# Attention and experts: the row of softmax shifts by a block transpose on VectorE and one DMA from ScalarE

### What is the reference?

```python
xn = layernorm(x)
# attention
xq = einsum('btd,hrd->bthr', xn, Q)
xk = einsum('bud,hrd->buhr', xn, K)
scores = einsum('bthr,buhr->bthu', xq, xk) / sqrt(128)
attn = softmax(scores, axis=3)
a = einsum('bthu,bud,hde->bte', attn, xn, VO)
# experts: top-1 gate, capacity, relu(x w1 + b1) w2 + b2, scaled by the gate
out = x + a + ffn(xn, wg, w1, b1, w2, b2)
```

### What was edited?

`negmax` becomes a 128x128 tile in which the four reductions fill columns 0, 32, 64 and 96. One VectorE instruction transposes its 32x32 blocks into `shift_rows`; partitions 0, 32, 64 and 96 then each hold 128 shifts. ScalarE waits for it and issues one DMA of those four partitions into row 0 of `q_ml`, between the scaled output copies and the second half's exponentials. The shifts arrive in the order (g j i) instead of (j g i), so the queries are read in that order from `q_hh` by the score matmul, the low queries are written in it, and `o` is put back in natural order by the copy to `o_sb`. The two identity matmuls and the two row copies are gone. The fourth maximum matmul moves ahead of the second half of the scores, the transfer into `k_1h` moves one step later, and some one-time loads change place.

```diff
-        negmax = [sb(f"negmax{i}", [P, 2, 33], fp32r) for i in range(2)]
+        negmax = sb("negmax", [P, P])
+        shift_rows = sb("shift_rows", [P, P])
...
+        def from_natural(ap):
+            return ap.rearrange("p (j g i) -> p g j i", j=NT, g=4)
+        def from_blocked(ap):
+            return ap.rearrange("p (g j i) -> p g j i", j=NT, g=4)
...
 # SyncE
+                if k % 2 == 0 and Step(quad, k - 1).real() and a3.real():
+                    lay_out_keys_again(Step(quad, k + 2), 0, a3)
+                    lay_out_keys_again(a3, 1, a3)
...
-                        lay_out_keys_again(a3, 0, a4)
-                        lay_out_keys_again(a4, 1, a4)
...
 # ScalarE
-                    act.activation(o_sb[s2.par][:, :], values_bank(s2)[:, :], ACT.Copy).then_inc(o_ok, 1)
+                    act.activation(from_natural(o_sb[s2.par][:, :]), from_blocked(values_bank(s2)[:, :]), ACT.Copy).then_inc(o_ok, 1)
...
                 if s2.real():
                     normalise(1)
+                if s1.real():
+                    act.wait_ge(row_ok, s1.n + 1)
+                    act.dma_start(q_ml[s1.slot][0:1, :].rearrange("o (g i) -> o g i", g=NT).bitcast(fp32),
+                                  shift_rows[0:P:32, :]).then_inc(shift_in[s1.par], 16)
                 if s.real():
                     exponentials(1)
                     high_part(1)
-                if s1.real():
-                    act.wait_ge(shift_made, s1.n + 1)
-                    act.activation(q_ml[s1.slot][0:1, 0:T // 2], M[1][0:1, 0:T // 2], ACT.Copy).then_inc(shift_ok, 1)
...
 # VectorE
+                        dve.tensor_reduce(negmax[:, j * 32:j * 32 + 1], M[j % 2], AX.X, ALU.max, negate=True).then_inc(max_ok, 1)
...
                 if s1.real():
-                    maxima(range(2, NT))
+                    maxima(1)
+
+                    dve.wait_ge(max_ok, s1.n * NT + NT)
+                    if s.real():
+                        dve.wait_ge(shift_in[s.par], (s.quad * 2 + s.slot // 2 + 1) * 16)
+                    dve.transpose(shift_rows[:, :], negmax[:, :]).then_inc(row_ok, 1)
                 if s.real():
                     low_part(0)
-                if s1.real():
-                    dve.wait_ge(shift_made, s1.n + 1)
-                    dve.tensor_copy(q_ml[s1.slot][0:1, T // 2:T], M[1][32:33, 0:T // 2]).then_inc(shift_rest_ok, 1)
...
 # TensorE
-                        pe.matmul(o, k_hl[s.slot][:, key], q_hh[s.slot][:, :], start=True, stop=False)
+                        pe.matmul(o, k_hl[s.slot][:, key], from_natural(q_hh[s.slot][:, :]), start=True, stop=False)
...
-                    pe.wait_ge(shift_ok, s.n + 1)
-                    pe.wait_ge(shift_rest_ok, s.n + 1)
+                    pe.wait_ge(shift_in[s.par], (s.quad * 2 + s.slot // 2 + 1) * 16)
...
                 if s1.real():
-                    maxima(range(2, 3))
+                    maxima(1)
                 if s.real():
                     scores(1)
-                if s1.real():
-                    maxima(range(3, NT))
                 if before.real() and s.real():
                     values(0)
-                if s1.real():
-                    pe.wait_ge(max_ok, s1.n * NT + NT)
-                    for i in range(2):
-                        last = pe.matmul(M[1][0:33, i * P:(i + 1) * P], negmax[s1.par][:, i, :], ident_r[:, :], start=True, stop=True)
-                    last.then_inc(shift_made, 1)
```

More of the change, by code:

```diff
@@ L133, in attention_and_experts @@
         ident = sb("ident", [P, P])
-        ident_r = sb("ident_r", [P, P], fp32r)
         upto = sb("upto", [P, P], bf16)
@@ L143, in attention_and_experts @@
         SC = [bank("SC0", 2), bank("SC1", 2)]
-        M = [bank("M0"), bank("M1")]
+        Mboth = bank("M", 2)
+        M = [Mboth[:, 0:512], Mboth[:, 512:1024]]
         OUT = [bank("OUT0"), bank("OUT1")]
@@ L230, in attention_and_experts @@
         max_ok = sem("max_ok")
-        shift_made = sem("shift_made")
-        shift_ok = sem("shift_ok")
-        shift_rest_ok = sem("shift_rest_ok")
+        shift_in = [sem(f"shift_in{i}") for i in range(2)]
+        row_ok = sem("row_ok")
+        half_made = sem("half_made")
         scores_made = sem("scores_made")
@@ L421, in expert_io @@
                         load_w2(e + 1, 1 - q)
-            for k in range(-4, 1):
+            for k in range(-4, 2):
+                one(0, k)
+            load_w1(0)
+            sp.wait_ge(w_ok, 4)
+            for k in range(2, 4):
                 one(0, k)
@@ L429, in _ @@
                          zeros[:, :].unsqueeze(1).to_broadcast([P, SLOTS // P, D])).then_inc(zero_ok, 16)
-            one(0, 1)
             sp.dma_start(b1_raw, b1.rearrange("e (n f) -> (e n) f", f=P)).then_inc(bias_in, 16)
             sp.dma_start(b2_sb[:, :, :], b2.rearrange("(o e) m -> o e m", o=1).to_broadcast([P, E, D])).then_inc(bias_in, 16)
-            load_w1(0)
             for q in range(2):
                 load_w2(q, q)
-            sp.wait_ge(w_ok, 4)
-            for k in range(2, 4):
-                one(0, k)
             with sp.Fori(1, EXPERTS_AT - 1) as quad:
@@ L463, in _ @@
                 one(QUADS - 2, k)
+            one(QUADS - 1, 0)
             for b in range(B):
@@ L495, in _ @@
                 pool.memset(k_1h[i][0:R, :].bitcast(fp32), 0.0).then_inc(pad_ok, 1)
-            for i in range(2):
-                pool.memset(negmax[i][:, :, :].bitcast(fp32), 0.0).then_inc(pad_ok, 1)
-            pool.wait_ge(pad_ok, 10)
+            pool.memset(negmax[:, :], 0.0).then_inc(pad_ok, 1)
+            pool.wait_ge(pad_ok, 9)
             for i in range(4):
@@ L515, in load_tokens @@
                     if b > 0 and half == 0:
-                        pool.wait_ge(shift_made, b * H + 2)
+                        pool.wait_ge(half_made, b * H)
                     elif b > 0:
@@ L693, in one @@
                     high_part(1)
-                if s1.real():
-                    act.wait_ge(shift_made, s1.n + 1)
-                    if not s1.at_least(4):
-                        act.wait_ge(pad_ok, 14)
-                    act.activation(q_ml[s1.slot][0:1, 0:T // 2], M[1][0:1, 0:T // 2], ACT.Copy).then_inc(shift_ok, 1)
                 if a4.real():
@@ L806, in _ @@
             link(last)
-            dve.wait_ge(const_ok, 1)
-            dve.tensor_copy(ident_r[:, :], ident[:, :]).then_inc(const_ok, 1)
             def one(quad, k):
@@ L812, in one, with maxima @@
                 s2, s1, a4 = Step(quad, k - 2), Step(quad, k + 1), Step(quad, k + 4)
-                def maxima(tiles):
-                    for j in tiles:
+                def maxima(half):
+                    for j in range(half * 2, half * 2 + 2):
                         dve.wait_ge(m_made, s1.n * NT + j + 1)
-                        if j == 0 and not s1.at_least(2):
-                            dve.wait_ge(pad_ok, 10)
+                        if j == 0 and not s1.at_least(1):
+                            dve.wait_ge(pad_ok, 9)
                         elif j == 0:
-                            dve.wait_ge(shift_made, s1.n - 1)
-                        dve.tensor_reduce(negmax[s1.par][:, j % 2, j // 2 * 32:j // 2 * 32 + 1], M[j % 2][:, :], AX.X, ALU.max,
-                                          negate=True).then_inc(max_ok, 1)
+                            dve.wait_ge(row_ok, s1.n)
+                        dve.tensor_reduce(negmax[:, j * 32:j * 32 + 1], M[j % 2], AX.X, ALU.max, negate=True).then_inc(max_ok, 1)
                 def low_part(half):
@@ L840, in one @@
                 if s1.real():
-                    maxima(range(0, 2))
+                    maxima(0)
                 if s2.real():
@@ L845, in one @@
                 if s1.real():
-                    maxima(range(2, NT))
+                    maxima(1)
+                    dve.wait_ge(max_ok, s1.n * NT + NT)
+                    if s.real():
+                        dve.wait_ge(shift_in[s.par], (s.quad * 2 + s.slot // 2 + 1) * 16)
+                    if not s1.at_least(4):
+                        dve.wait_ge(pad_ok, 13)
+                    dve.transpose(shift_rows[:, :], negmax[:, :]).then_inc(row_ok, 1)
                 if s.real():
                     low_part(0)
-                if s1.real():
-                    dve.wait_ge(shift_made, s1.n + 1)
-                    if not s1.at_least(4):
-                        dve.wait_ge(pad_ok, 14)
-                    dve.tensor_copy(q_ml[s1.slot][0:1, T // 2:T], M[1][32:33, 0:T // 2]).then_inc(shift_rest_ok, 1)
                 if s2.real():
@@ L864, in one @@
                     laid_out(dve, quad, k, (k_hl_in, 32) if k % 2 else (q_ml_in, 16))
-                    dve.tensor_tensor(lo_part(a4), proj_bank(a4)[:, :], hi_part(a4).bitcast(fp32),
-                                      ALU.subtract).then_inc(lo_ok, 1)
+                    made, hi, lo = proj_bank(a4)[:, :], hi_part(a4).bitcast(fp32), lo_part(a4)
+                    if k % 2 == 0:
```

(25 more changed lines are left out.)

### What does the profiler show before the change?

The page is one execution under the profiler, slowest core; times in us unless marked ns, Lnnn a source line. Parts: engine busy times, 40 slices in busy tenths (PEclk is TensorE's granted clock), DMA queues, the critical chain, the costliest instruction groups (busy, mean ns, idle before and its releaser), DMA issues.

```text
span 556.4 us, 10988 instructions
## 1 busy us (share of the span) xinstructions
PE 529.7 (95%) x2761; PEld 438.3 (79%) x2761; DVE 473.7 (85%) x830; ACT 411.3 (74%) x746; POOL 95.2 (17%) x114
## 2 busy tenths in 40 slices
PE   3389999999999999999999999999999999999996
PEld 3277888878988888888888888888888888888884
DVE  6677999996647999999999999999999999999983
ACT  2556888882216888888888888888888888888885
POOL 6243873002214833000000020000000110000000
PEclk9688999999999999999999999999999999999999
DMA  9967865564554665555555565555555655555600
GB/s 247 202 172 193 201 167 142 127 146 109 150 151 120 170 176 123 132 132 132 132 120 122 121 158 120 122 132 132 132 129 120 163 122 123 121 122 132 155 17 19
DMA packets 63861, 76.59 MB, mean 138 GB/s; under 512 B 8896, under 2 KB 36576, under 8 KB 63840
## 3 DMA queue, kind: packets, MB, share of 16 engines
q1 hardware_dynamic: 59584, 70.05, 53.4%
q0 software_dynamic: 1664, 4.20, 2.4%
q10 hardware_dynamic: 2592, 2.10, 1.5%
HBM read 11.29 MB, written 4.72 MB: 29 GB/s over the span
## 4 chain that ended last, share of the span: by engine, by line
PE 92%; DVE 3%; DMA 2%; ACTq 1%; issue 1%; ACT 1%; SPq 0%
PE M L1012 11%; PE SC L1025 11%; PE OUT L1040 11%; PE OUT L1039 11%; PE SC L1026 10%; PE OUT L1041 10%; PE OUT L1069 10%; PE OUT L1100 3%; PE OUT L1101 3%; PE OUT L1102 3%; PE OUT L1166 2%; PE M L1166 2%; PE M L1085 1%; DMA k_hl<-lo_made 1%; PE SC L1155 1%; PE SC L1157 1%
## 5 line engine op out<-in xcount | busy, mean ns | idle before, releaser
L821 DVE TENSOR_REDUCE negmax<-M 128x1 fp32r<-128x512 f32 x256 | 170.2, 685 | 37.4 <-PE M L1012 33.8
L666 ACT ACTIVATE probs<-SC 128x1024 f32<-128x1024 f32 x128 | 133.5, 1043 | 69.8 <-PE SC L1026 69.8
L830 DVE TENSOR_TENSOR p_lo<-probs,p_hi 128x1024 fp32r<-128x1024 f32 x128 | 155.2, 1213 | 2.0 <-ACT p_hi L675 1.9
L675 ACT ACTIVATE p_hi<-SC 128x1024 fp32r<-128x1024 f32 x128 | 134.1, 1048 | 0.0
L1012 PE MATMUL M<-k_hl,q_hh 128*128 128x512 f32 x256 | 98.3, 426 | 9.4 <-DMA k_hl<-lo_made 7.6
L1025 PE MATMUL SC<-q_hh,k_hl 128*128 128x512 f32 x256 | 101.6, 397 | 0.0
L1026 PE MATMUL SC<-q_ml,k_1h 128*128 128x512 f32 x256 | 101.3, 396 | 0.0
L1040 PE MATMUL OUT<-p_hi,xa_cur 128*128 128x512 f32 x252 | 100.1, 397 | 0.0
L1039 PE MATMUL OUT<-p_hi,xa_cur 128*128 128x512 f32 x252 | 99.7, 396 | 0.0
L1041 PE MATMUL OUT<-p_lo,xa_cur 128*128 128x512 f32 x252 | 99.4, 394 | 0.0
L659 ACT ACTIVATE y_sb<-OUT,rden 128x128 f32<-128x128 f32 x256 | 80.5, 375 | 2.7 <-DVE rden L837 2.5
(11 more groups left out here) (169 smaller groups left out, 590.0 us busy)
## 6 DMA issues: line engine op xcount, KB each, us to landing
q_hh<-hi_made SPq DMA_DIRECT2D x124, 128.0 KB, 2.3
k_hl<-hi_made SPq DMA_DIRECT2D x62, 128.0 KB, 2.2
k_hl<-lo_made SPq DMA_DIRECT2D x62, 128.0 KB, 2.4
q_ml<-lo_made SPq DMA_DIRECT2D x62, 128.0 KB, 2.4
k_1h<-hi_made SPq DMA_DIRECT2D x62, 128.0 KB, 2.4
w_cur<-W SPq DMA_DIRECT2D x60, 128.0 KB, 2.0
w_cur<-in_L_ffn_w SPq DMA_DIRECT2D x16, 256.0 KB, 3.0
xa_cur<-xa POOLq DMA_DIRECT2D x8, 256.0 KB, 2.6
```

The costliest lines, as they stand in the source:

```text
L666: act.activation(probs[half][:, :], SC[half][:, :], ACT.Exp, scale=SCALE)
L675: act.activation(p_hi[s.par][:, half * 2:half * 2 + 2, :].rearrange("p n t -> p (n t)"), SC[half][:, :], ACT.Exp, scale=SCALE).then_inc(p_ ...
L821: dve.tensor_reduce(negmax[s1.par][:, j % 2, j // 2 * 32:j // 2 * 32 + 1], M[j % 2][:, :], AX.X, ALU.max, negate=True).then_inc(max_ok, 1)
L830: dve.tensor_tensor(lo, probs[half][:, :], hi.bitcast(fp32), ALU.subtract).then_inc(p_lo_ok, 1)
```

### How long did it take before?

| | before |
|---|---|
| time, median of 3 | 557.93 us (557.86 to 558.64) |
| profiled execution: time / span | 558.25 us / 556.4 us |
| TensorE busy, matmuls | 529.7 us, 95% |
| VectorE busy | 473.7 us, 85% |
| ScalarE busy | 411.3 us, 74% |
| chain that ended last: TensorE's share | 92% |
| 256 reductions for the maxima (VectorE) | 685 ns each |
| 128 low parts of the probabilities (VectorE) | 1213 ns each |
| reciprocals, two a step (VectorE) | 164 ns each |
| low part of a projection (VectorE) | 691 ns each |
| q_ml row copies: VectorE / ScalarE | 416 / 357 ns each |
| DMA of q_ml, issue to landing, median | 2.4 us |

### What happened to the run time?

New time over old: 1.0372, so slower.

The changed kernel takes 579.25 us (median, 577.54 to 581.30) against 558.28 us before: ratio 1.0372, 95% interval 1.0332 to 1.0412. The sign was forecast; the time lies 2.25 us above the range, and the loss is 21 us where 8.6 us were forecast.

What follows compares the result with a forecast made beforehand. TensorE was taken to bound the kernel at 7.31 us a step; a ring of 7.48 us would replace it, and 57 steps at +0.17 us give +9 us: 566.5 us, range 547 to 577.

Steps and rivals of the forecast that it cites:

- The sign: Whole kernel: slower than before the change, given a chance of 0.56, against 0.36 for faster and 0.08 for within 0.2%.
- TensorE is freed of 0.17 us a step by the loss of two small matmuls: TensorE, each step: 0.63 us pass where two full matmuls need 0.46, so 0.17 us freed, about 10 us over 57 steps.
- The issue holds ScalarE up and closes a ring: VectorE and ScalarE, each step: the row's DMA issue (0.37 us) precedes the second exponential; the loop sums to 7.48 us.
- The counter-argument: ScalarE's sequencer runs ahead during the scaled copies, the loop stays at 7.1 us, giving 548 us; faster had chance 0.36.
- The fourth maximum matmul, which must wait for the second reduction, as the place where a late ring stops TensorE: TensorE, ahead of the scores: this matmul waits for VectorE's second reduction, so lateness there stops TensorE directly; no separate size.
- The row's landing fits into the step, and the permuted layouts cost nothing: Each step: the row DMA's landing, some 2.3 us, fits into the rest of the step; permuted layouts count as nothing.
- Transfers moved on SyncE ... I count as nothing: SyncE's queue: the moved transfers were given a cost of nothing.

### Why was the prediction right in sign and too small in size?

**The main cause.** The changed kernel took 579.25 us and the one before 558.28. ScalarE's issue of the row's DMA, placed ahead of the second half's exponential, costs 16.9 us, most of it in the steady steps at 0.31 us each: with the wait and the issue moved behind that exponential and nothing else changed, the kernel took 562.31 us. SyncE's new order of the one-time transfers costs 7.7 us: with the old order alone put back it took 571.57 us. With both it took 554.25 us (ratio to the kernel before 0.9938, interval 0.9919 to 0.9957). So the kernel is 0.6% faster than before the change once both are out of the way.

**TensorE is freed of 0.17 us a step by the loss of two small matmuls: right in the main.** With the issue behind the exponential two steady steps took 14.38 us against 14.64 before, 0.13 us a step, which is three quarters of it. No run took out the two matmuls alone.

**The issue holds ScalarE up and closes a ring: right as a mechanism; that its length came out right is in part luck.** The ring of one step runs from the four reductions for the maxima through the transpose (VectorE), the issue and the second half's exponential and `p_hi` (ScalarE) to the low parts (VectorE), behind which the next step's reductions stand. The prediction added up 7.48 us for it. The changed kernel's steady steps take 7.70 and 7.30 us in turn, 7.50 in the mean, against 7.32 before. One turn of its trace, from one step's first reduction (402.09) to the next one's (409.47), is made up so; the turn behind it took 7.61 us:

| part of the ring | added up, us | in the trace, us |
|---|---|---|
| four reductions with the reciprocals between them | 3.0 | 2.64 |
| transpose, to the start of the issue | 0.25 | 0.35 |
| issue, to the start of the exponential | 0.37 | 0.67 |
| exponential and `p_hi` of the second half | 1.96 | 1.98 |
| low part of the probabilities | 1.2 | 1.14 |
| low part of the projection | 0.7 | 0.60 |
| sum | 7.48 | 7.38 |

The issue's term was too small by 0.30 us: 0.51 us for the issue itself, where the shortest kind in SyncE's queue had been taken (its issues for `q_ml` took 0.60 us in the median), and 0.16 us from its end to the exponential. The transpose took 0.31 us and not 0.25. The reductions and the two low parts were too large by about as much, since each starts before the one ahead of it has ended. That these errors nearly cancel is luck. The total was also rounded down: 57 steps at 0.17 us are 9.7 us and not 9, and the forecast had 8.6; the steps from the 12th to the 59th copy into `o_sb` (ScalarE makes one such copy in each step) lost 9.8 us.

The counter-argument, that ScalarE's sequencer runs ahead during the scaled copies and hides the issue, was half true. In the turn shown the issue began at 405.08, 0.04 us behind the transpose, while the copies ran until 405.54; but it ended at 405.59 and the exponential began at 405.75. ScalarE stood idle 0.22 us in this turn and 0.44 us in the next, and moving the issue gave back 0.31 us a step, not the whole 0.51.

The issue's part was then tested in both directions. With the issue alone moved behind the exponential and the wait for the transpose left ahead of it, the kernel took 563.93 us; with a second issue of the same kind ahead of the first it took 609.18 us, in steps of 8.0 us, 0.50 us more each for 0.53 us more of issue. The Trainium skill, Perfetto Trace Analysis, section DMA Instruction — HWDGE (DVE, Sync), says that a sequencer is free for its next instruction only at the end of the profiled issue; the trace agrees, since the exponential started 0.16 us behind the issue's end.

**The fourth maximum matmul, which must wait for the second reduction, as the place where a late ring stops TensorE: right, as the place and not as the cause.** In the changed kernel the load of its weights waits 0.41 us in one step for that reduction and 0.24 us in the next. With this matmul put back behind the second half of the scores the kernel took 607.76 us: the fourth reduction, the transpose and the issue all came later, and the steps grew to 7.91 and 8.02 us. With the issue ahead of the exponential, the early place was needed.

**The row's landing fits into the step, and the permuted layouts cost nothing: right.** With the same layouts and the row issued at the same point of the step (4.49 us into it; 4.50 in the changed kernel), moving the exponential ahead of it let the steps fall to 7.19 us in the mean, so neither held TensorE up in the steps of 7.50 us. The copy into `o_sb` takes 599 ns after and 600 before.

**"Transfers moved on SyncE ... I count as nothing": this step failed.** The term stood at nothing without a reason, and it measured 7.7 us. With the old order alone put back the kernel took 571.57 us, which lies inside the range forecast (547 to 577). At the start the new order puts the zero fill, both biases and two expert weights ahead of the `k_1h` transfers of heads 6 and 7, counted from 0. The queue of SyncE, TensorE's wait and the time from issue to landing of the transfers into `k_1h` in the changed kernel:

```profile
72.60 0.63 SPq L441 DMA_DIRECT2D expert_rows_in<-eo  x1
73.28 3.00 SPq L443 DMA_DIRECT2D eo<-in_L_ffn_b  x1
76.32 1.22 SPq L444 DMA_DIRECT2D b_sb<-in_L_ffn_b  x1
77.58 1.16 SPq L406 DMA_DIRECT2D w_cur<-in_L_ffn_w  x2
78.85 1.40 SPq L354 DMA_DIRECT2D k_1h<-hi_made  x2
...
87.89 0.79 PE L1026 MATMUL SC<-q_hh,k_hl 128*128 128x512 f32 x1 [4.20 <-DMA k_1h<-hi_made]
...
DMA to landing us min/median/max: 2.3/2.6/8.7
```

The issues come 6 us later than they could (72.60 to 78.85 goes to the others), and the transfers then land up to 8.7 us after issue (2.6 in the median), behind some 2.3 MB of bulk transfers. TensorE waits 4.2 us. And after the wait its matmuls run slowly, as the busy time by stretch shows (us, busy us of each engine, granted clock, DMA share, GB/s; the waiting stretch, the one behind it, and one further on):

```profile
83.80:87.80 4.00, 0.00 (x0) 0.00 (x0) 0.03 (x1) 0.00 (x0) 3.09 (x4) 0.77 1.09 197
88.20:91.80 3.60, 3.60 (x13) 3.17 (x13) 2.14 (x5) 2.78 (x6) 2.69 (x4) 0.50 0.97 251
93.00:98.00 5.00, 5.00 (x23) 4.04 (x22) 3.88 (x6) 3.15 (x5) 4.08 (x4) 1.00 0.53 159
```

A granted clock of 0.50 is the level of 1.2 GHz; it came right after 4.2 us without a matmul. The long step and the slow one behind it, from the 4th to the 6th copy into `o_sb`, cost 7.0 us together (13.11 + 8.51 against 7.40 + 7.25). With the old order alone put back they took 7.80 + 7.30, 6.5 us less.

**A third loss was in no term.** The step from the 2nd to the 3rd copy into `o_sb` took 12.03 us against 7.41. VectorE's low part took 3.96 us there instead of 1.2, beside a GpSimd operation of 3.49 us, and TensorE waited 2.42 us for what followed it. Here are the two in the changed kernel, with the clock of TensorE that followed:

```profile
55.31 3.49 POOL L514 TENSOR_TENSOR xa<-xn,xa 128x1536 fp32r<-128x1536 f32 x1
...
55.91 3.96 DVE L834 TENSOR_TENSOR p_lo<-probs,p_hi 128x1024 fp32r<-128x1024 f32 x1 [0.90 <-ACT p_hi L683]
...
61.20:65.00 3.80, 3.71 (x10) 2.72 (x10) 3.76 (x8) 3.04 (x7) 0.00 (x0) 0.61 0.59 139
```

Before the change the order was the other one: the low part ran from 57.35 to 58.56 us, a small GpSimd cast beside it took 2.10 us (0.20 in the changed kernel), and the long GpSimd operation ran only from 58.58 to 62.08. The Trainium skill, SBUF — State Buffer, section SBUF: two separate sides, says that a VectorE operation with two SBUF inputs and a GpSimd operation that reads SBUF exclude each other, and the later one waits for the whole of the earlier. The trace agrees: GpSimd's ends at 58.80, and the low part ends 1.07 us behind that.

The low part meets a GpSimd operation again in two later steps, and there the traces have both orders. First the kernel before, then the one with the wait and the issue behind the exponential:

```profile
329.36 1.21 DVE L830 TENSOR_TENSOR p_lo<-probs,p_hi 128x1024 fp32r<-128x1024 f32 x1
329.51 2.21 POOL L603 TENSOR_TENSOR acc<-acc,xn 128x512 f32<-128x512 f32 x1 [5.64 <-DVE acc L859]
...
334.96 1.29 POOL L611 TENSOR_TENSOR acc<-acc,xn 128x512 f32<-128x512 f32 x1 [4.97 <-DVE acc L865]
335.32 2.01 DVE L835 TENSOR_TENSOR p_lo<-probs,p_hi 128x1024 fp32r<-128x1024 f32 x1 [0.45 <-ACT p_hi L683]
```

With VectorE first, GpSimd's operation takes 2.21 us and the step stays at 7.24 us; with GpSimd first, the low part takes 2.01 us and the step 7.89 us where its neighbours take 7.1 and 7.3. Before the change VectorE went into these low parts without a gap; now it stands idle ahead of them (0.90 us at 55.91, 0.45 us at 335.32), and GpSimd's operation starts in that gap.

The long low part of the early step is there in both kernels with the old SyncE order as well (3.93 and 4.51 us), so that order does not cause it. No run kept the two apart, so that this meeting costs the 4.6 us is read from the traces and not shown by a run.

A further 2.6 us were lost between the 11th and 12th copy, around the experts (21.31 us against 18.71). With the issue behind the exponential that stretch took 18.69 us, with SyncE's old order 18.92 us, with both 19.42 us. TensorE's granted clock over the stretch was 0.92 in the changed kernel and 1.00 in the one before and in these three; why it fell was not looked for, and this cause stays open.

### What carries over to other kernels?

A DMA issued by a compute engine can hold back that engine's next instruction until the issue has ended, here 0.51 us for only 2 KB: put it behind the long instruction that heads the chain, where it runs beside it, and not ahead of it. When an engine that had slack becomes part of a ring, add up the ring instead of looking at busy shares; TensorE's share moved by one point while its chain share fell from 92% to 32%. And read one-time transfers where they run: a reordering that is free in the loop can delay a transfer in the first steps, and behind the two long waits of TensorE here (4.2 and 2.4 us) its granted clock was 0.50 and 0.61. An engine that is given slack can also let another one in first: where VectorE and GpSimd meet, look which of them starts first.

### What did the runs show of the hardware?

- ScalarE's DMA issue took 511 ns in the median (499 at least, 1106 at most) for four rows of 512 bytes, as long as SyncE's 0.50 us for `w_cur` (128 KB). It ran beside an activation that was already under way (405.08 to 405.59 beside the copies that ended at 405.54), and held back only the next one, by 0.22 and 0.44 us in two turns.
- The VectorE transpose of the 32x32 blocks of 128x128 fp32 took 311 ns, nearly the same in all 64 steps (311 to 315).
- A low part of the probabilities on VectorE (two inputs of 128x1024 fp32, 1.2 us alone) that started behind a GpSimd operation ended 1.07 to 1.09 us behind that operation's end in five meetings, whether this one took 3.5 or 1.3 us.
- The steady steps alternate, 7.70 and 7.30 us in the changed kernel and 7.40 and 7.24 before. With the issue doubled they come to 7.97 and 8.02 us, and the added issue shows nearly in full.
